# Low-weight LoRA products of two consecutive passes paired on 64-row groups, in a gated cross-attention and routed-LoRA kernel

**Profile.** How to read it: one execution, slowest core, us unless ns; L and a number is a source line. 1 busy time by engine, 2 the same in 40 slices (tenths; PEclk the granted TensorE clock), 3 DMA queues, 4 the chain that set the end, 5 groups by cost and what they waited for, 6 DMA issues and landing times.

```text
span 1178.7 us, 33034 instructions
## 1 busy us (share of the span) xinstructions
PE 1084.4 (92%) x12416; PEld 803.8 (68%) x12416; DVE 1008.0 (86%) x2034; ACT 816.7 (69%) x1802; POOL 316.0 (27%) x229
## 2 busy tenths in 40 slices
PE   1229999999999999999999999999999999999997
PEld 1226767777776777777777777777777777767764
DVE  5787989889898988989898898989899898988754
ACT  4658577777867777776877777686777768677442
POOL 1323232312323241232323133232313223231200
PEclk9999999999999999999999999999999999999999
DMA  6832040311203031210403031040313103020000
GB/s 237 302 89 92 20 145 20 108 53 61 82 18 143 18 121 39 80 63 18 143 18 125 36 105 39 17 142 18 125 36 107 53 13 129 0 91 20 1 19 18
DMA packets 42773, 87.41 MB, mean 74 GB/s; under 512 B 6256, under 2 KB 15088, under 8 KB 42096
## 3 DMA queue, kind: packets, MB, share of 16 engines
q1 hardware_dynamic: 42736, 86.91, 21.0%
HBM read 78.25 MB, written 8.65 MB: 74 GB/s over the span
## 4 chain that ended last, share of the span: by engine, by line
PE 71%; DVE 12%; ACT 9%; issue 5%; DMA 2%; SPq 0%; ACTq 0%; POOL 0%; DVEq 0%; POOLq 0%
PE hid L909 34%; PE y L909 21%; PE u_lora L909 5%; PE gates_av L909 4%; PE ring L909 4%; ACT hid L421 3%; DVE xoo L759 2%; ACT L421 2%; DVE hid L591 1%; DVE gv_l L602 1%; DMA xoo<-in_w2t 1%; ACT L505 1%; PE ring L1081 1%; DVE uc L811 1%; ACT gv_h L443 1%
## 5 line engine op out<-in xcount | busy, mean ns | idle before, releaser
L909 PE MATMUL hid<-xT_h,w_h 128*128 128x256 f16 x1024 | 280.3, 274 | 2.6 <-ACT hid L421 0.9
L909 PE MATMUL hid<-xT_h,w_l 128*128 128x256 f16 x1024 | 280.0, 273 | 0.0
L909 PE MATMUL hid<-xT_l,w_h 128*128 128x256 f16 x1024 | 279.9, 273 | 0.0
L421 ACT ACTIVATE hid<-hid,b1s 128x256 f32<-128x256 f32 x512 | 205.9, 475 | 63.2 <-DVE gv_l L605 38.0
L909 PE MATMUL y<-w_h,gv_h 128*128 128x512 f16 x512 | 194.4, 380 | 1.8 <-DVE xoo L759 1.0
L909 PE MATMUL y<-w_l,gv_h 128*128 128x512 f16 x512 | 194.0, 379 | 0.0
L463 ACT ACTIVATE decay<-decay,acol 128x128 f32<-128x128 f32 x512 | 154.3, 387 | 2.0 <-DMA decay<-mscr 1.8
L909 PE MATMUL y<-w_h,gv_l 128*128 128x512 f16 x512 | 149.2, 380 | 0.0
L909 PE MATMUL u_lora<-a,gv_h 128*128 128x128 f16 x1024 | 140.0, 219 | 6.6 <-ACT gv_h L443 5.7
L401 POOL TENSOR_TENSOR st<-st,mhalf 128x16 f32<-128x16 f32 x32 | 102.3, 3198 | 155.6 <-DVE st L650 155.6
L441 ACT ACTIVATE gv_h<-hid 128x512 f16<-128x512 f32 x128 | 80.3, 628 | 79.6 <-DVE hid L585 79.0
(11 more groups left out here) (181 smaller groups left out, 2399.3 us busy)
## 6 DMA issues: line engine op xcount, KB each, us to landing
decay<-mscr SPq DMA_DIRECT2D x64, 512.0 KB, 5.5
xin<-in_x SPq DMA_DIRECT2D x16, 512.0 KB, 3.4
kin<-in_ctx_T SPq DMA_DIRECT2D x16, 512.0 KB, 8.6
vin<-in_ctx_tok SPq DMA_DIRECT2D x16, 512.0 KB, 3.4
xres<-in_x SPq DMA_DIRECT2D x16, 512.0 KB, 7.9
out<-xoo SPq DMA_DIRECT2D x16, 512.0 KB, 2.8
hid<-in_w1t SPq DMA_DIRECT2D x2, 1024.0 KB, 9.8
xoo<-in_w2t SPq DMA_DIRECT2D x2, 1024.0 KB, 10.1
```

Source lines behind the costliest of these rows:

```text
L421: act.activation(hid[:, int(second), i % 2, k * T:(k + 1) * T], H[i % 2][:, k * T:(k + 1) * T], ACT.Gelu_apprx_tanh, bias=b1s[:, 2 * i + k ...
L909: return pe.matmul(out_, l, r, start=start, stop=stop, skip_group_check=True)
```

**Timings so far.**

| | before |
|---|---|
| median of three runs (lowest to highest) | 1179.05 us (1178.66 to 1179.16) |
| profiled execution: its time, its span | 1180.39 us, 1178.7 us |
| TensorE products busy, share of span | 1084.4 us, 92% |
| TensorE weight loads | 803.8 us, 68% |
| VectorE | 1008.0 us, 86% |
| ScalarE | 816.7 us, 69% |
| GpSimd | 316.0 us, 27% |
| granted TensorE clock | 0.998 |
| `hid<-zs,b1w_h`, `hid<-zs,b1w_l`: products of each | 512, 512 |

**Reference program.**

```python
# x: (32, 128, 512) fp32, ctx: (32, 128, 512) fp32
x = x + tanh(g_xattn) * mlstm(layernorm(x), ctx, ctx, ...)     # 16 heads of 32
x = x + tanh(g_ffn) * ffn(layernorm(x), ...)

def ffn(x):                      # D = 512, F = 2048, E = 8 experts, R = 8, top K = 2
    w_topk, idx_topk = top_k(softmax(x @ W_r.T + b_r), K)
    base1 = x @ W1.T + b1
    u1 = einsum('nd,erd->ner', x, A1)
    for k in range(K):
        z1 = (u1 * one_hot(idx_topk[:, k], E)[:, :, None]).reshape(N, E * R)
        h = gelu(base1 + z1 @ B1_rf * SCALING)
        u2 = einsum('nf,erf->ner', h, A2)
        z2 = (u2 * one_hot(idx_topk[:, k], E)[:, :, None]).reshape(N, E * R)
        y = h @ W2.T + b2 + z2 @ B2_rf * SCALING
        res = res + w_topk[:, k:k + 1] * y
```

**Modification.** In passes 2 to 7, `lora` and `delta` are replaced by three parts. `high(i, 0)` and `high(i - 1, 1)` issue the products of the high weights over all 128 rows. `low_pair(i)` issues the low weights' products over only 64 rows each: the high part of z for the first choice on rows 0 to 63, into the bank of pass `i`, next to the high part of the second choice's difference on rows 64 to 127, into the bank of pass `i - 1`. To have the difference's high part on rows 64 to 127, the router writes its low part first there, so its two split operations become four. The products of low weight with z's low part are no longer formed in these passes. `base_p` and `del_p` of the two passes are both signalled from `low_pair`. In passes 2 and 4 the scores of heads follow `low_pair` directly; in pass 2 the products of `z2s` with `b2w` come behind those scores; in pass 4 `products(m, 0)` comes before the LoRA products. The transposes of `z2sp` come before pass 2's LoRA products. Passes 0 and 1, and the last `delta`, are as before.

```diff
--- before.py
+++ after.py
@@ -186,7 +186,7 @@
         ln2, rs2, xn_d = cnt("ln2", 3), cnt("rs2", 2), cnt("xn_d", 2)
         xt_p, xt_h, xt_l = cnt("xt_p", 2), cnt("xt_h", 2), cnt("xt_l", 2)
 
-        ro_p, ro_d, ro_e, z_p, z_s = cnt("ro_p", 1), cnt("ro_d", 23), cnt("ro_e", 1), cnt("z_p", 2), cnt("z_s", 2)
+        ro_p, ro_d, ro_e, z_p, z_s = cnt("ro_p", 1), cnt("ro_d", 25), cnt("ro_e", 1), cnt("z_p", 2), cnt("z_s", 2)
 
         base_p, g0_a, del_p, g1_a = cnt("base_p", NS), cnt("g0_a", 2 * NS), cnt("del_p", NS), cnt("g1_a", 2 * NS)
 
@@ -673,7 +673,7 @@
                 both = rt[:, 2:2 + 4 * NE].rearrange("p (i n) -> p i n", i=2)
                 oh0 = both[:, 0, :].rearrange("p (b e) -> p b e", b=2)
                 ohd = both[:, 1, :].rearrange("p (b e) -> p b e", b=2)
-                k = [19 if tail else 0]
+                k = [21 if tail else 0]
 
                 def step(ins, fence=True):
 
@@ -714,9 +714,11 @@
                 step(tt(zf[:, :, :, :], u1s[:, :, :].unsqueeze(1).to_broadcast([P, 2, 2 * NE, RK]),
                         both.unsqueeze(3).to_broadcast([P, 2, 2 * NE, RK]), ALU.mult))
                 zfv = zf[:, :, :, :].rearrange("p i (b e) r -> p (i b) (e r)", b=2)
-                step(dve.tensor_copy(zsp[:, :, 0, :], zfv))
-                step(tt(zsp[:, :, 1, :], zfv, zsp[:, :, 0, :], ALU.subtract))
-                assert k[0] == 19
+                step(dve.tensor_copy(zsp[:, 0:2, 0, :], zfv[:, 0:2]), False)
+                step(dve.tensor_copy(zsp[:, 2:4, 1, :], zfv[:, 2:4]))
+                step(tt(zsp[:, 0:2, 1, :], zfv[:, 0:2], zsp[:, 0:2, 0, :], ALU.subtract), False)
+                step(tt(zsp[:, 2:4, 0, :], zfv[:, 2:4], zsp[:, 2:4, 1, :], ALU.subtract))
+                assert k[0] == 21
 
             def weights(j):
                 done = sum(parts[:j])
@@ -929,6 +931,23 @@
                                   start=False, stop=(a == 1))
                 last.then_inc(done.sem, 1)
 
+            def high(n, i, which):
+
+                for k in range(2):
+                    f = 2 * i + k
+                    mm(H[i % 2][:, k * T:(k + 1) * T], b1w[0][:, f * P:(f + 1) * P], zs[:, which, :], start=False)
+
+            def low_pair(n, i):
+
+                for k in range(2):
+                    for which, j, done in ((0, i, base_p), (1, i - 1, del_p)):
+                        rows = slice(which * R64, (which + 1) * R64)
+                        f = 2 * j + k
+                        last = mm(H[j % 2][:, k * T:(k + 1) * T], b1w[1][rows, f * P:(f + 1) * P], zs[rows, which, :],
+                                  start=False, stop=True)
+                        if k == 1:
+                            last.then_inc(done.sem, 1)
+
             def delta(n, i):
                 pe.wait_ge(g0_a.sem, g0_a.at(n, 2 * i + 2))
                 lora(n, i, 1, del_p)
@@ -1002,17 +1021,17 @@
                 for i in range(NS):
                     if ok(t) and i > 1:
                         base(t, i)
-                        lora(t, i, 0, base_p)
-
+                    if i == 4 and ok(m):
+                        products(m, 0)
                     if i == 2 and ok(u_):
                         pe.wait_ge(z2_d.sem, z2_d.at(u_, 6))
                         for b in range(2):
                             last = pe.transpose(R[0][:, b * R64:(b + 1) * R64].bitcast(F16)[:, 0:P],
                                                 z2sp[:, b].rearrange("p a r -> p (a r)"), identh[:, :])
                         last.then_inc(z2_p.sem, 1)
-                    if i == 4 and ok(m):
-                        products(m, 0)
-                        scores(m, 4, t)
+                    if ok(t) and i > 1:
+                        high(t, i, 0)
+
                     if i == 0:
                         if ok(u_):
                             second(u_, NS - 2)
@@ -1033,7 +1052,7 @@
                             pe.wait_ge(lo_d.sem, lo_d.at(u_, 2 * NS))
                             piece(NS - 1, 0, 0)
                         if ok(t):
-                            pe.wait_ge(ro_d.sem, ro_d.at(t, 19))
+                            pe.wait_ge(ro_d.sem, ro_d.at(t, 21))
                             for j in range(4):
                                 last = pe.transpose(R[1][:, j * R64:(j + 1) * R64].bitcast(F16)[:, 0:P],
                                                     zsp[:, j].rearrange("p a r -> p (a r)"), identh[:, :])
@@ -1061,7 +1080,18 @@
                             piece(NS - 1, 1, 1).then_inc(w2_p.sem, 1)
                     else:
                         if ok(t):
-                            delta(t, i - 1)
+                            pe.wait_ge(g0_a.sem, g0_a.at(t, 2 * i))
+                            high(t, i - 1, 1)
+                            low_pair(t, i)
+                        if i == 2 and ok(m):
+                            if ok(u_):
+                                pe.wait_ge(z2_s.sem, z2_s.at(u_, 1))
+                            scores(m, 0, t)
+                            pe.wait_ge(mx_d.sem, mx_d.at(m, 4))
+                            apart(pe, m, passed)
+                            pe.transpose(G[:, 480:512], MT[:, :], ident[0:HB, 0:HB]).then_inc(em_p.sem, 1)
+                        if i == 4 and ok(m):
+                            scores(m, 4, t)
                         if i == 2 and ok(u_):
                             pe.wait_ge(z2_s.sem, z2_s.at(u_, 1))
                             for b in range(2):
@@ -1080,11 +1110,6 @@
                                 for c in range(DC):
                                     last = pe.transpose(R[b][:, c * P:(c + 1) * P], qn[:, b, c * P:(c + 1) * P], ident[:, :])
                                 last.then_inc(qt_p.sem, 1)
-                        if i == 2 and ok(m):
-                            scores(m, 0, t)
-                            pe.wait_ge(mx_d.sem, mx_d.at(m, 4))
-                            apart(pe, m, passed)
-                            pe.transpose(G[:, 480:512], MT[:, :], ident[0:HB, 0:HB]).then_inc(em_p.sem, 1)
                         if i == 7 and ok(p):
 
                             pe.wait_ge(lf_d.sem, lf_d.at(p, 1))
```

**Predicted.** TensorE, busy 92% of the span, was taken as the bound. Four lone blocks at 0.01 us, 0.19 us beside scores and 0.2 us in pass 2 gave 0.43 us per step, times 16 = 7 us: 1172 us, range 1163 to 1179.

**Effect.** The kernel needs nearly the same time, 0.23% more.

The kernel with the change takes 1182.03 us (median of 10 runs, 1179.5 to 1183.54) against 1178.98 us before (10 runs, 1177.9 to 1180.18): ratio 1.0023, 95% interval 1.0015 to 1.0031. It is slower by 3 us, where 7 us less was forecast.

What follows compares the result with a forecast made beforehand.

Steps and rivals of the forecast that it cites:

- The bound: Where the change acts, TensorE was said to bound the kernel, busy 92% of the span.
- Pass 7, a missing term: Pass 7's pair block was counted among four standing alone, each gaining 0.01 us a step.
- Pass 2, a wrong sign: In pass 2, z2 transposes 0.44 us earlier but last y products later: 0.2 us gained a step.
- The block beside scores: Pairs beside head scores, which pay the turn already, were to win about 0.19 us each.
- the start of the second row group: In each pass with pairs, about 0.03 us was taken off the 0.22 us saved.
- The lone blocks: In four passes, pairs without scores save 0.19 us and pay 0.18 us for turns: 0.01 us gained each.
- The strongest way to slower: 64-row pairs turn more dearly, also beside scores: 0.28 us in all six blocks, 5 us slower, 1184 us; slower given 0.10.
- The router's split: Splitting the two router operations adds about 0.15 us on VectorE, before a wait that has slack.

**Why the prediction was wrong.**

The kernel became slower by 0.23% (1.0015 to 1.0031) because the new order makes two other engines late, which costs TensorE more than the row-group pairs save: 0.44 us against 0.24 us in each step of 68 us. With the order kept and the low-weight products again over 128 rows the kernel took 1185.84 us and the step 68.64 us, against 68.40 us with pairs and 68.20 us before the change.

The forecast added up, for one step, 0.04 us gained by four pair blocks that stand alone, 0.19 us by the one beside the scores of pass 4, and 0.2 us in pass 2: 0.43 us.

- **The bound.** It was said that TensorE bounds the kernel. Its products do follow each other closely in most of the step, but at two places a chain over ScalarE and VectorE ends last, and the change lengthened both.
- **Pass 7, a missing term.** The forecast counted the lone block of pass 7 as worth 0.01 us and nothing lost. It priced TensorE's products and not the signals. The pair block signals the first choice's product together with the second's, after both sets of high products and a turn, so the first signal comes 0.29 us later. In pass 7 ScalarE stands idle for exactly that signal and loads the GELU table (1.28 us) only behind it; VectorE's sum and `uc` follow, and TensorE waits 0.23 us more a step. With pass 7 alone put back, the kernel took 1178.63 us, ratio to before 0.9993, and the wait for `uc` fell from 9.2 to 6.2 us. The Trainium skill ("ScalarE: Activation LUTs", section "Step-by-step: what each stage is for") says that the compiler puts the load right before the activation that needs it; the traces agree, the load starts when ScalarE's wait for the product ends (0.95 us of idle, then the load).
- **Pass 2, a wrong sign.** The forecast saw that `xoo` delays the pass's next `y` products and that the transposes coming 0.44 us sooner help ScalarE, and counted 0.2 us gained although the last `y` products come later. The earlier transposes did come through (`gv_l` is 0.44 us sooner, and TensorE no longer waits 0.20 us for `z2s`). But the `y` products behind the scores made VectorE wait 0.44 us for them, and `xoo` started 0.08 us later than before, with TensorE's next `y` products behind it. The step that failed is taking a part of the sooner chain as gained without working out when the other input of `xoo` is ready: the later of the two decides. With the `y` products put ahead of the scores the kernel took 1175.49 us, ratio 0.9959 (0.9944 to 0.9974).
- **The block beside scores, too large.** A gain of 0.19 us was forecast, since the scores were thought to pay for the turn already; in the sum it stands once, for pass 4. Measured, 0.11 us: the turn from 64-row to 32-row groups costs 0.10 us as well. The Trainium skill ("TensorEngine Tiling (Array Packing)", "Key Properties") states that changing the tiling mode drains TensorE; the trace agrees as far as a gap of about 0.1 us stands at each change between 128, 64 and 32 rows. The 0.03 us that the forecast took off for the start of the second row group has no row behind it; the two products of a pair start 0.003 us apart.
- **The lone blocks, about right.** A gain of 0.01 us each from 0.19 us saved and 0.18 us for two turns was forecast; 0.02 us was measured for the block (turns of 0.09 and 0.11 us), and 0.01 us or less for its pass. The strongest way to slower that was named, dearer turns at 0.28 us a block in all six, was not what made it slower: two turns take 0.20 us.
- **The router's split** was said to fall before a wait with slack. It does: VectorE's next operations start 0.12 us later, and a few instructions on, where it waits for GpSimd's `pe_`, it starts at 8.35 us of the step, before at 8.36 us.

The sum as it came out, a step: pass 2 +0.08, from there to the second-layer products of pass 7 -0.11, the wait for `uc` behind them +0.23; 0.20 us in all, 2.6 us over 13 steady steps.

With both orders mended and all pairs but that of pass 7 kept, the kernel took 1172.63 us, ratio 0.9942. That it lies near the 1172 us forecast for the change as it was is in part luck. The step is 0.52 us shorter than before, of which pass 2 gives 0.44 us (0.2 was forecast) and pass 4 0.10 us (0.19 was forecast). In pass 2 the pair is now a lone block worth 0.02 us; of the rest, 0.36 us are TensorE's waits for `z2s` (0.20 us) and for `xoo` (0.16 us before its first `y` product), which go with the earlier transposes. So most of that gain comes from the order and not from the pairs. What the earlier transposes give without any pair was not run.

**What to carry to other kernels.**

When products are merged or moved on the busiest engine, work out for each signal that rides on them when it now fires and which idle engine waits for it: here 0.29 us of lateness ahead of a table load cost 0.23 us a step. Whether loading the table ahead of that wait would hide the lateness was not tried. Where an operation has two inputs, one made earlier and one later, only the later one counts. Row groups paid a turn of about 0.1 us each time their size changed; an estimate from these turns is that a block of less than some 0.4 us of full-row products, with half the product time to save, gains nothing alone.

**What the runs showed of the hardware.**

- Into 64-row groups from full rows 0.09 us, out of them 0.10 to 0.11 us, and 0.10 us from 64-row pairs to 32-row scores. Two 64-row products of 256 columns on different rows start 0.003 us apart, and the next such pair 0.12 us later, where full-row products start 0.11 us apart: about half the time for four products, turns left out.
